# A Mamba-2 block and a routed MoE layer on one core: expert outputs scattered by token and choice, their rows cleared in the first stage

## The edit

Each slot row gets 8 more elements (pitch 520): VectorE writes the token's four slot numbers plus one and its token number behind each normalised row, the scatter carries them along, and for each expert VectorE works out from them the row `4 * token + choice` of every slot (`target`). GpSimd then scatters each expert's output to that row of `made_rows`, which now has 8192 rows, and the last part loads a chunk's four rows a token with one plain 1 MB transfer. Rows that no slot writes must be zero: 1 MB of `made_rows` is cleared in each of the 16 chunk steps of the first stage, and the clearing of `slot_rows` is cut into the same 16 steps. Constants are shared by both stages; four chunks of x2, the gate's weights and `shared_gate` are loaded before the barrier. The shared expert is computed beside routing for 10 chunks, not 9; the order of transposes, logits and shared-expert matmuls, and that of transfers, is changed with it.

```diff
-            def clear_rows():
-                wait(zero_set, 1)
-                sp.dma_start(rows_dram[0:SLOTS, :].rearrange("(p e) h -> p e h", e=EXPERTS),
-                             zeros[:, :].unsqueeze(1).to_broadcast([P, EXPERTS, HID])).then_inc(zero_st, 16)
+            def clear_rows(s):
+                if here(s):
+                    wait(zero_set, 1)
+                    sp.dma_start(rows_dram[2 * P * s:2 * P * (s + 1), :].rearrange("(p a) h -> p a h", a=2),
+                                 zeros[:, :].unsqueeze(1).to_broadcast([P, 2, PITCH2])).then_inc(zero_st, 16)
+
+            def clear_made(s):
+                if here(s):
+                    sp.dma_start(made_rows[s, :, :].rearrange("p (k h) -> p k h", h=HID),
+                                 zeros[:, 0:HID].unsqueeze(1).to_broadcast([P, TOPK, HID])).then_inc(zero_st, 16)
...
             for s in range(-3, CHUNKS + 4):
                 step(s)
-                if s == 4:
-                    clear_rows()
+                clear_rows(s)
+                clear_made(s)
+                if s == CHUNKS + 1:
+                    load_early()
...
-EARLY = 9
-ORDER = [0, 9, 1, 10, 2, 11, 3, 12, 4, 13, 5, 14, 6, 7, 15, 8]
+EARLY = 10
+ORDER = [0, 1, 2, 3, 10, 4, 5, 11, 6, 7, 12, 8, 13, 9, 14, 15]
...
             for e in range(4):
                 load_slots(e)
+            for u in range(7, EARLY):
+                store_early(u)
+                load_base(u + 4)
...
-                    if e - 1 + NBUF < EXPERTS:
-                        on.wait_ge(dne_ps, e)
-                        load_out(e - 1 + NBUF)
-                    store_made(e - 1)
-            store_made(EXPERTS - 1)
...
+            def load_made(i):
+                on.wait_ge(comb_rd, i - 3)
+                sp.dma_start(got(i), made_rows[ORDER[i], :, :]).then_inc(got_ld[i % 4], 16)
+
+            on.wait_ge(gue_ps, EXPERTS)
+            for e in range(EXPERTS - 4, EXPERTS):
+                on.wait_ge(ob_st[e % 4], 16 * (e // 4 + 1))
+            for i in range(4):
+                load_made(i)
+            for i in range(CHUNKS):
+                store_final(EARLY + i)
+                if i + 4 < CHUNKS:
+                    load_made(i + 4)
+                if i > 0 and i + 3 < CHUNKS:
+                    load_base(EARLY + i + 3)
...
-            for i in range(CHUNKS):
-                on.wait_ge(comb_rd, i - 3)
-                for k in range(TOPK):
-                    nc.gpsimd.indirect_dma_start(
-                        out=got(i, k), out_offset=None, in_=made_dram,
-                        in_offset=bass.IndirectOffsetOnAxis(ap=row_of[:, ORDER[i], k:k + 1], axis=0),
-                        bounds_check=SLOTS - 1, oob_is_err=False).then_inc(got_ld[i % 4], 16)
+            for e in range(EXPERTS):
+                on.wait_ge(dest_rd, e + 1)
+                on.wait_ge(ob_rd, e + 1)
+                nc.gpsimd.indirect_dma_start(
+                    out=made_dram, out_offset=bass.IndirectOffsetOnAxis(ap=dest[:, e % 4:e % 4 + 1], axis=0),
+                    in_=ob(e), in_offset=None, bounds_check=TOKENS * TOPK - 1,
+                    oob_is_err=False).then_inc(ob_st[e % 4], 16)
...
+            def target(e):
+
+                p = e % 2
+                on.wait_ge(xe_ld[e % 4], 16 * (e // 4 + 1))
+                if e >= 4:
+                    on.wait_ge(ob_st[e % 4], 16 * (e // 4))
+                own.then(nc.vector.scalar_tensor_tensor(out=match[:, p, :], in0=tail(e), scalar=rowno[:, e:e + 1],
+                                                        in1=choice[:, :], op0=ALU.is_equal, op1=ALU.mult))
+                own.then(nc.vector.tensor_reduce(found[:, p:p + 1], match[:, p, :], AX.X, ALU.add))
+                nc.vector.tensor_scalar(dest[:, e % 4:e % 4 + 1], found[:, p:p + 1],
+                                        xn[:, e % 4, TOKEN_AT:TOKEN_AT + 1], float(FAR), ALU.add, ALU.add)\
+                    .then_inc(dest_rd, 1)
...
+            down(EARLY - 2)
             turn_expert(0)
+            down(EARLY - 1)
             for e in range(EXPERTS):
                 gates_expert(e)
```

More of the change, by code:

```diff
@@ L82 @@
 XT_SLOTS = 12
+PITCH2 = HID + 8
+TOKEN_AT = HID + TOPK
+FAR = 65536
+RUNS = (((0, 4),), ((0, 4),), ((0, 2), (2, 2)), ((0, 4),))
 SLOTS = EXPERTS * CAP
@@ L109 @@
 VECS = 11
+class Early(NamedTuple):
+    ident: Any
+    tri: Any
+    half_exp: Any
+    eps: Any
+    zeros: Any
+    xn: Any
+    gbias: Any
+    sg: Any
+    x2i: Any
 class Waits:
@@ L355, in step, with load_early @@
                 ecum_out(s)
-            def clear_rows():
-                wait(zero_set, 1)
-                sp.dma_start(rows_dram[0:SLOTS, :].rearrange("(p e) h -> p e h", e=EXPERTS),
-                             zeros[:, :].unsqueeze(1).to_broadcast([P, EXPERTS, HID])).then_inc(zero_st, 16)
+            def clear_rows(s):
[7 more added lines that the diff above has]
+                                 zeros[:, 0:HID].unsqueeze(1).to_broadcast([P, TOPK, HID])).then_inc(zero_st, 16)
+            def load_early():
+                wait(xnT_ps, CHUNKS)
+                sp.dma_start(early.xn[0:EXPERTS, :], gate_w).then_inc(early_ld, 16)
+                sp.dma_start(early.gbias[:, :], gate_bias.rearrange("(a n) -> a n", a=1).to_broadcast([P, EXPERTS]))\
+                    .then_inc(early_ld, 16)
+                sp.dma_start(early.sg[:, :, :], shared_gate.rearrange("(p k) f -> p k f", k=KH)).then_inc(early_ld, 16)
+                wait(xn_rd, CHUNKS)
+                wait(xb_rd, CHUNKS)
+                for c in range(4):
+                    wait(x2_st[c % 2], 16 * (c // 2 + 1))
+                    sp.dma_start(early.x2i[:, c, :], x2_rows[c, :, :]).then_inc(early_ld, 16)
             for s in range(-3, CHUNKS + 4):
                 step(s)
-                if s == 4:
-                    clear_rows()
+                clear_rows(s)
+                clear_made(s)
+                if s == CHUNKS + 1:
+                    load_early()
             for p in range(2):
                 sp.wait_ge(x2_st[p], 16 * (CHUNKS // 2))
-            sp.wait_ge(zero_st, 16)
+            sp.wait_ge(zero_st, 16 * 2 * CHUNKS)
+            sp.wait_ge(early_ld, 16 * 7)
         @block.gpsimd
@@ L1232, in moe_stage @@
         incl = sb("incl", [P, BATCH, EXPERTS])
-        fits = sb("fits", [P, BATCH, EXPERTS])
+        fits = gt
         pick = sb("pick", [P, TOPK, BATCH * EXPERTS])
-        part = sb("part", [P, TOPK, BATCH * EXPERTS])
+        part = early.xn[:, :].rearrange("p (k e) -> p k e", k=TOPK)
         place = sb("place", [P, TOPK, BATCH])
+        token_i = sb("token_i", [P, CHUNKS], I32)
+        rowno_i = sb("rowno_i", [P, EXPERTS], I32)
+        rowno = sb("rowno", [P, EXPERTS])
+        choice = sb("choice", [P, TOPK])
+        match = sb("match", [P, 2, TOPK])
+        found = sb("found", [P, 2])
+        dest = sb("dest", [P, 4], U32)
         row_of = sb("row_of", [P, CHUNKS, TOPK], U32)
@@ L1336, in store_final @@
                 sp.dma_start(out_rows[USES[u], :, :], bx[:, u % 4, :]).then_inc(bx_st[u % 4], 16)
[L1338 to L1344, removed]
+            sp.dma_start(su[:, :, :], shared_up.rearrange("(p k) f -> p k f", k=KH)).then_inc(sh_ld, 16)
             sp.dma_start(sd[:, :, :], shared_down.rearrange("(k p) f -> p k f", p=P)).then_inc(sh_ld, 16)
-            for c in range(4, 6):
+            for c in range(4, 8):
                 load_x(c)
@@ L1350, in _ @@
             load_expert(0)
-            for c in range(6, 8):
+            for c in range(8, 10):
                 load_x(c)
             load_expert(1)
+            store_early(0)
+            load_base(4)
+            for c in range(10, 12):
+                load_x(c)
             load_expert(2)
-            for c in range(8, 10):
+            store_early(1)
+            load_base(5)
+            for c in range(12, 14):
                 load_x(c)
             load_expert(3)
[L1358 to L1369, removed]
+            store_early(2)
+            load_base(6)
             for c in range(14, 16):
                 load_x(c)
-            for u in range(2, EARLY):
-                store_early(u)
-                load_base(u + 4)
+            load_expert(4)
+            store_early(3)
+            load_base(7)
+            load_expert(5)
+            store_early(4)
+            load_base(8)
+            load_expert(6)
+            store_early(5)
+            load_base(9)
+            load_expert(7)
+            store_early(6)
+            load_base(10)
             def load_slots(e):
@@ L1394, in _ @@
                     load_slots(e + 4)
-                if e > 0:
-                    if e - 1 + NBUF < EXPERTS:
-                        on.wait_ge(dne_ps, e)
-                        load_out(e - 1 + NBUF)
-                    store_made(e - 1)
-            store_made(EXPERTS - 1)
[L1402 to L1405, removed]
+                if 0 < e <= EXPERTS - NBUF:
+                    on.wait_ge(dne_ps, e)
```

(244 more changed lines are left out.)

143 lines of the change are left out of this document (61 added, 82 removed).

## The program it belongs to

```python
def _moe(x, topk_idx, topk_w, w1, w2, w3):
    flat_e = topk_idx.reshape(-1)
    oh = jax.nn.one_hot(flat_e, E, dtype=jnp.int32)
    pos = (jnp.cumsum(oh, axis=0) * oh).sum(-1) - 1
    keep = pos < CAP                                  # the rest of an expert's tokens is dropped
    slot = jnp.where(keep, pos, CAP)
    x_rep = jnp.repeat(x, K, axis=0)
    buf = jnp.zeros((E, CAP, H), x.dtype).at[flat_e, slot].set(x_rep, mode='drop')
    h = jax.nn.silu(jnp.einsum('ech,ehf->ecf', buf, w1)) * jnp.einsum('ech,ehf->ecf', buf, w3)
    ob = jnp.einsum('ecf,efh->ech', h, w2)
    y = ob[flat_e, jnp.minimum(slot, CAP - 1)]
    y = jnp.where(keep[:, None], y, 0.0)
    return (y.reshape(n, K, H) * topk_w[:, :, None]).sum(1)

topk_idx, topk_w = _gate(x, gate_w, gate_bias)        # sigmoid scores, 2 of 4 groups, then 4 experts
shared = jax.nn.silu(x @ shared_gate) * (x @ shared_up) @ shared_down

x = x + mamba(_layernorm(x), ...)                     # first stage: SSD over chunks of 128 tokens
x = x + (_moe + shared)(_layernorm(x), ...)           # second stage
```

## Baseline

| | before |
|---|---|
| median of 3 runs | 1115.29 us (1114.88 to 1122.44) |
| profiled execution, its own time | 1115.99 us |
| its span | 1114.1 us |
| TensorE, matmul busy | 995.7 us (89%) |
| VectorE busy | 746.8 us (67%) |
| ScalarE busy | 586.3 us (53%) |
| GpSimd busy | 295.1 us (26%) |
| moved by DMA | 200.81 MB, mean 180 GB/s |
| last x2 rows of the first stage | begin at 642.97 us |
| first scatter, last scatter | begin at 701.3 and 803.6 us |
| matmuls of the first expert | begin at 817.5 us |

### One profiled run, no edit

The page is one execution under the profiler, slowest core; times in us unless marked ns, Lnnn a source line. Parts: engine busy times, 40 slices in busy tenths (PEclk is TensorE's granted clock), DMA queues, the critical chain, the costliest instruction groups (busy, mean ns, idle before and its releaser), DMA issues. The chain is left out here.

```text
span 1114.1 us, 23386 instructions
## 1 busy us (share of the span) xinstructions
PE 995.7 (89%) x9050; PEld 822.0 (74%) x9050; DVE 746.8 (67%) x1813; ACT 586.3 (53%) x1470; POOL 295.1 (26%) x307
## 2 busy tenths in 40 slices
PE   2988999599999999999998849989969999999961
PEld 2977888487888888888886538867758888888840
DVE  4899999499999999999999625575311111113575
ACT  0498686498779887798879532221012222220000
POOL 2122312022321213122222120757500000004775
PEclk9999999699999999999998868898989999999996
DMA  7422446734344343434345077932259999713643
GB/s 278 167 108 82 170 174 240 270 111 160 117 171 153 127 146 145 180 116 155 117 161 194 18 262 279 325 145 70 68 188 352 373 364 366 274 58 95 188 143 96
DMA packets 85480, 200.81 MB, mean 180 GB/s; under 512 B 13936, under 2 KB 28860, under 8 KB 76922
## 3 DMA queue, kind: packets, MB, share of 16 engines
q1 hardware_dynamic: 74272, 185.71, 45.9%
q0 software_dynamic: 10240, 13.22, 3.9%
q10 hardware_dynamic: 858, 0.40, 0.1%
HBM read 174.41 MB, written 45.22 MB: 197 GB/s over the span
## 5 line engine op out<-in xcount | busy, mean ns | idle before, releaser
L499 ACT ACTIVATE L<-L,cum_s 128x128 f32<-128x128 f32 x1024 | 310.7, 394 | 26.0 <-DMA L<-cum_rows 25.8
L968 PE MATMUL bank<-xnT,win 128*128 128x131 f32 (+1 forms) x2304 | 275.8, 278 | 8.7 <-DMA win<-in_L_attn_W_in 7.7
L968 PEld LDWEIGHTS bank<-xnT,win 128*128 128x128 f32 x2304 | 268.3, 193 | 14.3 <-DMA win<-in_L_attn_W_in 7.9
L1473 POOL DMA_INDIRECT w1s<-made_rows,row_of x64 | 71.9, 1123 | 229.3 <-DMA made_rows<-m_xn 210.1
L1773 DVE SCALAR_TENSOR_TENSOR tg<-tg,mbank 128x256 f32<-128x256 f32 x32 | 13.5, 421 | 164.3 <-ACT tg L1571 164.3
L509 ACT ACTIVATE L<-L 128x2048 f32<-128x2048 f32 x64 | 121.9, 1905 | 0.1
L1108 PE MATMUL bank<-wout,y 128*128 128x512 f32 x256 | 117.1, 601 | 1.7 <-DVE y L806 1.7
L654 DVE SCALAR_TENSOR_TENSOR cvx<-bank,hw,cvx 128x128 f32<-128x128 f32 x384 | 112.6, 345 | 5.1
L688 DVE TENSOR_TENSOR L<-L,cbm 128x2048 f32<-128x2048 f32 x48 | 110.2, 2296 | 2.8 <-ACT L L509 2.8
L426 POOL TENSOR_TENSOR L<-L,cbm 128x2048 f32<-128x2048 f32 x16 | 74.2, 4635 | 99.9 <-ACT L L509 99.9
L1108 PEld LDWEIGHTS bank<-wout,y 128*128 128x128 f32 x256 | 47.8, 193 | 55.3 <-issue 53.2
(11 more groups left out here) (209 smaller groups left out, 1590.8 us busy)
## 6 DMA issues: line engine op xcount, KB each, us to landing
L<-cum_rows SPq DMA_DIRECT2D x64, 1024.0 KB, 5.6
w1s<-in_L_ffn_w SPq DMA_DIRECT2D x32, 512.0 KB, 4.8
w3s<-in_L_ffn_w SPq DMA_DIRECT2D x32, 512.0 KB, 6.3
w2s<-in_L_ffn_w SPq DMA_DIRECT2D x32, 512.0 KB, 6.7
slot_rows<-zeros SPq DMA_DIRECT2D x1, 8192.0 KB, 25.1
m_xn<-slot_rows SPq DMA_DIRECT2D x32, 256.0 KB, 6.4
made_rows<-m_xn SPq DMA_DIRECT2D x32, 256.0 KB, 6.4
out<-bx SPq DMA_DIRECT2D x25, 256.0 KB, 2.3
```

The source lines that it names most:

```text
L499: ins = nc.scalar.activation(row, row, ACT.Relu, scale=-1.0, bias=cum_s[:, n % 2, q * PH + h:q * PH + h + 1])
L968: ins = nc.tensor.matmul(into[:, t * wide:(t + 1) * wide], win[:, k, c0 + t * P:c0 + (t + 1) * P], xnT[:, n % 2, k, HALO - halo:HALO + P], ...
L1473: nc.gpsimd.indirect_dma_start(out=got(i, k), out_offset=None, in_=made_dram, in_offset=bass.IndirectOffsetOnAxis(ap=row_of[:, ORDER[i], k ...
```

## Timing with the edit

The edit saved 3.0% of the run time.

The kernel after the change takes 1081.53 us (median of 4 runs, 1079.15 to 1088.59), the one before 1115.09 us on the same chip: a ratio of 0.970 (95% interval 0.965 to 0.976), 33.6 us less. The profiled execution of after took 1081.16 us and has a span of 1079.4 us.

What follows compares the result with a forecast made beforehand. It took the stall behind the 8 MB clear in the first stage and the 64 gathers in the last part to bound the kernel: 1115 - 10 - 25 - 4 = 1076 us, 8 in 10 between 1060 and 1096.

Steps and rivals of the forecast that it cites:

- The last part: After the experts: plain loads replace 64 gathers (91 us in all), so 75 us in place of 100, -25 us.
- The first stage: Chunk steps before routing: some 15 us of stall behind the 8 MB clear go, small clears cost 5 us; net -10 us.
- The rival: First stage: clears delay L pieces by 4.8 us in each of 16 steps, 77 us, ending at 1148 us; slower by over 1%: 0.03.
- Routing: Stage before the experts: one more chunk +10.6 us, against about 4 us constants and loads, 7.0 us slots, x2 waits; net -4 us.
- The third: Routing stage: a few us of TensorE's waits for x2 were to go, counted against the added chunk's 10.6 us.
- The experts: Expert stage: stays bound by TensorE, with scatters and `target` fitting in idle time of GpSimd and VectorE; no change.

## Looking back

### Why the prediction was right

The forecast was 1076 us in a range of 1060 to 1096; measured were 1081.5 us. The main cause of the gain is the last part of the kernel, which shrank from 103.1 to 78.5 us because 64 indirect gathers, one behind the other on GpSimd, gave way to 16 plain loads; the second is the first stage, which lost a stall of 11 to 15 us behind one long transfer. Each of the two, made alone in the kernel before, gave its share: 17.6 us for the plain loads and 15.0 us for the split clear, 32.6 together, against 33.6 us for the whole change. Two terms of the forecast were off and in part they cancelled (the first stage 4 us better than forecast, routing 8 us worse), so some of the nearness of the total is luck. Term by term:

- The last part, forecast at -25 us, measured -24.6 us (both ends were some 3 us longer than forecast: 103.1 and 78.5 us, not 100 and 75). The gathers took GpSimd 71.9 us and 19.2 us of issue while DMA was busy about half of the time. With plain loads put into the old kernel alone, the part went from 103.1 to 83.1 us (1098.4 us in all), so the gathers are shown to be the cause. The last 4.6 us were not tested alone. They fit the tenth chunk of the shared expert, moved out of this part, since with plain loads alone TensorE was busy without a gap until 20 us before the end. The forecast had TensorE below the limit in the changed kernel, which holds only with that chunk gone. It took DMA (65 to 72 us) for the limit; with only two of a token's four rows loaded the part fell from 78.5 to 71.0 us, where VectorE has hardly a gap left.
- The first stage, forecast at -15 us for the stall and +5 for the new clears, measured -13.8 us between the first and the last x2o (VectorE's write of a chunk's result). With nothing but the slot clear cut into 16 steps the old kernel took 509.6 us there, against 524.4 and 520.9 us in two executions with the long clear: 11 to 15 us for the stall. The clears of the output rows added 1 to 3 us, not 5: this term was mis-sized. Some 1.6 MB a step fit between their issue and the moment ScalarE needs the next L (its decay matrix).
- The rival, clears that push the L loads back by their full time in each step (1148 us), is a mechanism that does act beyond that slack, at some 60% of its full time: one more 1 MB a step brought the kernel back up to 1110.7 us, 29 us for 16 steps, where the full time of 1 MB at the long clear's rate would have been 50 us.
- Routing, forecast at -4 us, measured +4.1 us: the step of the sum that failed. The tenth chunk was to cost 10.6 us and 14.6 us of idleness were to go: 4 us of constants and loads, 7 us for the first expert's slots, the rest waits for x2, the input rows of this stage. The first two did go, and more (the wait at the start of the stage from 11.3 to 4.5 us, that for the slots from 7.0 to none). The third is where it failed: TensorE's wait for ScalarE's copies of the transposed chunks, which stand behind the x2 loads and the norm, was to shrink and grew from 12.8 to 23.0 us. So TensorE's busy time rose by only 5.5 us, but its idleness fell only from 32.4 to 30.9 us. One cause of the longer wait is shown: the x2 loads of chunks 14 and 15 stood in the queue behind a store that waits for VectorE. With them issued ahead of it this wait was 17.2 us and the first expert started 5.8 us sooner after the first stage; the kernel's time, 1077.9 us, can't be told from 1081.5 within the intervals. What makes the rest of that wait is open.
- The experts, forecast as unchanged, measured 192.4 us against 193.5.
- Where the output rows are cleared turned out not to matter: cleared beside routing, the kernel took 1079.1 us against 1081.5, within the intervals. The gain is that of the new way of storing and loading the outputs, and of the split clear, not of the place of the 16 MB.

### What to carry to other kernels

A chain of indirect transfers costs their issue on GpSimd, one behind the other: put the index on the side where that engine has idle time (here the stores beside the experts, 32 scatters in 192 us), and keep the side on which the kernel waits plain and large. A long transfer that nothing waits for can still stall what is issued behind it in the same queue. Cut it so that a piece fits between its issue and the time at which the next load is needed, and read that slack from the timeline: here 0.5 MB and 1 MB a step fitted (the 1 MB cost 1 to 3 us in all), and 1 MB more in every step cost 29 us. Judge such a change by the length of the stage and not by the sum of the waits, which grew here (from 25.8 to 39.0 us for ScalarE) while the stage shrank. When work is moved to a stage with idle time, look first at what ends each idle stretch: a wait in the queue's program order stays, whatever work is put beside it.

### What the runs showed of the hardware

- The 8 MB clear took 25.1 us to land, and loads issued behind it in the queue waited for it, although they touch other memory.
- 128 gathered rows of 2 KB took GpSimd 1.12 us and 0.3 us more of issue; the 128-row scatters took 0.97 us. Between 1020 and 1060 us, in the last part, DMA moved 141 to 194 GB/s with the gathers and 360 to 379 GB/s with plain loads of 1 MB.
- The stretch before the first x2o differed by 5 us between executions of the same instructions (118.6 us in the kernel before, 124.0 us in the one that differed from it only in its last part): between 80 and 100 us TensorE's granted clock was 0.91 in one and 0.87 in the other. Which of the two comes from the other is not shown. Stages were therefore compared from their own first marker.
- ScalarE's norm of 128x512 elements took 1.30 us when it read its elements with a stride of four and 0.81 us when it read them in order. The stride then moved to TensorE's transposes: for the experts' rows their weight loads took 208 ns against 141 in the median, the matmuls 282 against 278 in the mean.
